# Message layers of a graph kernel: the `c` projection as two products of 128 stationary columns, from features that ScalarE keeps twice over

## Chip, cores and metric

The kernel runs on all 8 cores of one Trainium2 chip, each core on 16 of the 128 graphs. No core talks to another. The metric is the device time in microseconds (us) of the slowest core.

## What is computed

The input is `x` (128 graphs, 64 nodes, 128 features) and `adj` (128 graphs, 64 x 64). Four graph layers follow each other, each with a residual and a layer norm. The reference, cut to what matters here:

```python
# layer 0: two message rounds (l = 0, 1)
ai = einsum('bnd,od->bno', h, wi)          # projection "a"
aj = einsum('bnd,od->bno', h, wj)          # projection "c"
m = relu(ai[:, :, None, :] + aj[:, None, :, :] + b1[l])
m = einsum('bijd,od->bijo', m, w2[l]) + b2[l]
h = h + (m * adj_mask[..., None]).sum(axis=2)
# layer 1: attention over scores relu(pre) @ A2, softmax, aggregation
# layer 2: the same message form, then a layer norm of every message
h = relu(hi[:, :, None, :] + hj[:, None, :, :] + b1)
y = _layernorm(einsum('bijk,kl->bijl', h, W2) + b2, gamma, beta)
out = einsum('bij,bijh->bih', adj, y)
# layer 3: normalised graph convolution, relu
```

## The kernel before

A core holds its 16 graphs as 8 units of two graphs (`NU = 8`): a unit is 128 nodes x 128 features. The "near" stages do the message rounds by units `s`: 0 to 7 are the first round of layer 0, 8 to 15 the second (`NEAR_L0 = 16` ends them), and 16 to 23 the weighted sum of layer 2 (`l2b(s)`). Layer 1 and the forming and squaring of layer 2's messages (32 tiles) lie between units 15 and 16.

One unit goes over all engines. Every engine has its own instruction list, written out by hand, and the engines meet in semaphores:

- TensorE, `near_project` (line 362): `a` (line 373) is one product of the unit's features (stationary, 128 x 128) with `wi`. `c` (line 336, in `for_both_parities`) is wanted twice, in the partitions 0 to 63 and again in 64 to 127, for each of the two graphs. It is made by four products of 64 stationary columns (one graph's features) with `wj`, each into its half of the partitions. The features come from `x0_t` in units 0 to 7, from `xt_near` in 8 to 15 and from `xt2` in 16 to 23.
- ScalarE, `near_copy_ac`: takes `a` and `c` out of PSUM (`a_sb`, `c_neg`, `c_pos`).
- GpSimd, `near_split`: splits `a` + bias into three bf16 parts; SP's queue flattens them with DMAs into `spread`.
- TensorE, `near_spread` (line 408): spreads a tile of `a` over the partitions into a PSUM bank (`wide0`, `wide1`, `side`). A unit has eight such tiles, (k, b).
- VectorE, `near_form` (line 597): takes the maximum of that tile and `c_neg` into `pairs`, which frees the bank. From unit 6 on, in a "ring" unit (3 to 13 and 19 to 21), the last tile is formed by ScalarE and GpSimd instead (`near_copy_side`, line 420, `near_add`, line 430, `near_rectify`, line 440).
- TensorE, `near_weigh` (line 455): the sum products with the adjacency windows.
- The sums go over ScalarE (`near_copy_r`, line 548) and GpSimd (`near_select`) back to TensorE (`near_gather`, lines 470 and 472), ScalarE (`near_copy_rt`, line 555), TensorE (`near_output`, line 478), ScalarE (`near_copy_o`, line 560) and GpSimd (`near_join`).
- In units 8 to 15 the features come from the round before: `near_turn` (line 360) transposes them, and ScalarE's `near_copy_xt` (line 517) takes them out of PSUM, three units ahead.

TensorE's order in a unit is that of `near_pe`: four steps k. In step 1 it gives the sum product of the unit before, then the projection of unit s + 2 and the output product of unit s - 2; both stand in front of the next spread:

```python
            if k == 1 and s + 2 < last:
                near_project(pe, s + 2)
            if k == 1 and s - 2 >= first:
                near_output(pe, s - 2)
```

The projections of units 16 and 17 are made early, within layer 2's 32 tiles (`TILES + 8` and `TILES + 10`, products of line 1068, sums of line 1087). ScalarE's list there has a square (line 1075) for each half of a tile. Layer 3's products (line 1160) stand among the last units.

Of the kernel before, what the change touches and what calls it, by code (L numbers as in the profile page):

```python
# [25 lines left out]
P = 128  # L26
NB, N, D = 128, 64, 128
GB = NB // NCORES
NU = GB // 2
NG = 2  # L30
GU = NU // NG
CH = 512
TILES = 4 * GU
# [3 lines left out]
NEAR_L0 = 2 * NU  # L37
NEAR = 3 * NU
# [95 lines left out]
def maxed_through(s, k=3):  # L134

    return sum(tile[:2] <= (s, k) for tile in NEAR_DVE)


def pooled_through(s, k=3):

    return sum(tile[:2] <= (s, k) for tile in NEAR_POOL)
# [35 lines left out]
def after(eng, semaphore, count):  # L177

    if count > 0:
        eng.wait_ge(semaphore, count)  # L180


def program(nc, out, x_nodes, x_feats, adj_cross, adj_diag, adj_nodes_d, adj_rows_d,
# [3 lines left out]
    def sb(name, shape, dt=F32):  # L187
        return ctx.enter_context(nc.sbuf_tensor(name, shape, dt))
# [4 lines left out]
    def sems(prefix, names):  # L193
        return {nm: sem(f"{prefix}_{nm}") for nm in names.split()}

    with ctx:
# [3 lines left out]
        x0_t = sb("x0_t", [P, NU, P])  # L200
# [7 lines left out]
        xt2 = sb("xt2", [P, NU, P])  # L208
# [32 lines left out]
        a_sb = sb("a_sb", [P, 2, D])  # L241
        a_full = sb("a_full", [P, D])
        a_rest = sb("a_rest", [P, D])
        xt_near = sb("xt_near", [P, 4, P])
        r_sb = sb("r_sb", [P, 4, D])
        r_half = sb("r_half", [P, 2, D])
        r_own = sb("r_own", [P, 2, D])
# [36 lines left out]
        near_t, near_p = misc[:, 0:P], misc[:, P:4 * P]  # L284
# [5 lines left out]
        loaded = sems("loaded", "blocks_first block_of w0 w1 b1 rows cols ident sel x_nodes x_first x_feats blocks diag nodes adj_rows")  # L290
# [11 lines left out]
        near = sems("near", "t_filled xt_out ac_filled a_out c_out split flat0 flat1 windowed spreaded "  # L302
                            "maxed copied added rectified weighted r_out selected rt_filled rt_out o_filled o_out fin x_new")
        flat, flat_low = [near["flat0"], near["flat1"]], sem("flat_low")

        def flat_count(s):
# [5 lines left out]
        l2 = sems("l2", "staged lin_filled lin_out formed clipped relued y_filled squared scored std_out inverted weighed "  # L312
                        "turned blocks_out summed sum_out")
# [18 lines left out]
        def for_both_parities(bank, xt, mat):  # L332

            for b in range(2):
                for par in range(2):
                    m = nc.tensor.matmul(bank[par * N:(par + 1) * N, b * D:(b + 1) * D], xt[:, b * N:(b + 1) * N], mat,  # L336
                                         start=True, stop=True)
            return m


        def l2b(s):
            return s >= NEAR_L0

        def near_weights(s):
            return ((w[:, W1A, :], w[:, W1B, :], w[:, W2G, :]) if l2b(s) else
                    (w[:, WI0, :], w[:, WJ0, :], w[:, W2T0, :]) if s < NU else
                    (w[:, WI1, :], w[:, WJ1, :], w[:, W2T1, :]))

        def near_blocks(s):
            return (w_blocks if l2b(s) else adj_blocks)[:, s % NU, :]  # L350

        def near_xt(s):
            return xt2[:, s % NU, :] if l2b(s) else xt_near[:, s % 4, :] if s >= NU else x0_t[:, s, :]

        def near_turn(pe, s):

# [5 lines left out]
        def near_project(pe, s):  # L362

            wi, wj, _ = near_weights(s)
            if l2b(s):
                pe.wait_ge(l2["lin_out"], 3 * ((s % NU) // GU) + 1)
            elif s >= NU:
                pe.wait_ge(near["xt_out"], s - NU + 1)
            elif s in (0, 2):
                pe.wait_ge(loaded["x_feats" if s else "x_first"], 16)  # L370
            after(pe, near["rt_out"], s - 3)
            after(pe, near["c_out"], s)
            nc.tensor.matmul(near_p[:, 0:P], near_xt(s), wi, start=True, stop=True)  # L373
            for_both_parities(near_p[:, P:3 * P], near_xt(s), wj).then_inc(near["ac_filled"], 1)

        def near_bank(n):
            return (wide[0], wide[1], side)[NEAR_BANKS[n][0]]
# [55 lines left out]
        def near_rectify(act, s):  # L433

            if not near_by_pool(s, 3, 1):
                return
            m = NEAR_POOL.index((s, 3, 1))
            act.wait_ge(near["added"], m + 1)
            act.wait_ge(near["weighted"], 4 * s)
            nc.scalar.activation(pairs[:, pairs_slot(s, 3), 2 * CH:4 * CH], near_wide_a[:, m % 4, :], ACT.Relu) \  # L440
                .then_inc(near["rectified"], 1)
# [70 lines left out]

        def near_copy_xt(act, s):

            act.wait_ge(near["t_filled"], s - NU + 1)
            after(act, near["ac_filled"], s - 3)
            nc.scalar.copy(xt_near[:, s % 4, :], near_t).then_inc(near["xt_out"], 1)

        def near_copy_ac(act, s):
            act.wait_ge(near["ac_filled"], s + 1)  # L520
            after(act, near["split"], 5 * (s - 2) + 5)
            nc.scalar.copy(a_sb[:, s % 2, :], near_p[:, 0:P]).then_inc(near["a_out"], 1)  # L522
            after(act, near["maxed"], maxed_through(s - 4))
            after(act, near["added"], pooled_through(s - 4))
            after(act, near["rt_filled"], s - 3)
            src = near_p[:, P:3 * P].rearrange("p (b d) -> p b d", b=2)
            nc.scalar.mul(c_neg[:, s % 4], src, -1.0)
            nc.scalar.copy(c_pos[:, s % 4], src).then_inc(near["c_out"], 1)

        def near_window(act, s):  # L530

            if s == 0:
                act.wait_ge(consts, 1)
            if s in (0, 3):
                act.wait_ge(loaded["blocks" if s else "blocks_first"], 16)
            if l2b(s):
                act.wait_ge(l2["blocks_out"], 2 * ((s % NU) // GU) + 2)
            after(act, near["weighted"], 4 * (s - 3))
            dst = windows[:, s % 4].rearrange("p q (k c) -> p q k c", k=4)[:, :, :, 0:8]
            nc.scalar.copy(dst, near_blocks(s).rearrange("p (q k m) -> p q k m", q=4, k=4)) \  # L540
                .then_inc(near["windowed"], 1)
# [36 lines left out]
        def near_act_turn(act, s):  # L578
            near_rectify(act, s)
            if s - 1 >= (NEAR_L0 if l2b(s) else 0):  # L580
                near_copy_rt(act, s - 1)
            if NU <= s + 3 < NEAR_L0:
                near_copy_xt(act, s + 3)

        def near_form(s, k, b, v):
# [486 lines left out]
        def l2_square(act, tile, h):  # L1072
            act.wait_ge(l2["y_filled"], 2 * tile + h + 1)
            after(act, l2["scored"], tile - 1)
            nc.scalar.activation(squares[:, tile % 2, h, :], wide[h][:, :], ACT.Square, bias=cols[:, C_B2C:C_B2C + 1]) \  # L1075
                .then_inc(l2["squared"], 1)
# [43 lines left out]
        def l2_sum_act(act, g, bank):  # L1120
            act.wait_ge(l2["summed"], g + 1)
            nc.scalar.copy(node[:, group(g), SUM_W], bank[:, 0:GU]).then_inc(l2["sum_out"], 1)
# [301 lines left out]
        def _(act):  # L1424
# [6 lines left out]
            nc.scalar.copy(std[:, 0, 0:1], ones[:, :]).then_inc(table_in, 1)  # L1431
            near_copy_ac(act, 0)
            near_copy_ac(act, 1)
            for s in range(3):
                near_window(act, s)
            act.wait_ge(loaded["block_of"], 16)
# [63 lines left out]
            for tile in range(NG * TILES):  # L1500
                l2_square(act, tile, 0)
                relu_next = tile + 2 < NG * TILES and tile + 2 not in CLIPPED_BY_DVE
                if relu_next and tile >= 4:
                    l2_relu(act, tile + 2)
                if tile == 3:
                    l1_exp(act, 1)
                if tile == 6:
                    copy_blocks(act, l1, 1, misc)
                if tile == 8:
                    norm_std(act, 1, 1)  # L1510
                if tile == 10:
                    stage(act, 1, 1, xs2, l2["staged"])
                if 11 <= tile < 14:
                    l2_lin_act(act, 1, tile - 11)
                if tile == TILES + 1:
                    l2_std(act, 0)
                if tile == TILES + 6:
                    copy_blocks(act, l2, 0, misc)
                if tile == TILES + 8:
                    l2_sum_act(act, 0, misc)  # L1520
                if tile == TILES + 9:
                    near_copy_ac(act, NEAR_L0)
                if tile == TILES + 10:
                    near_window(act, NEAR_L0)
                if tile == TILES + 11:
                    near_copy_ac(act, NEAR_L0 + 1)
                if tile == TILES + 12:
                    near_window(act, NEAR_L0 + 1)
                if tile == TILES + 13:
                    near_window(act, NEAR_L0 + 2)  # L1530
                l2_square(act, tile, 1)
                if relu_next and tile < 4:
                    l2_relu(act, tile + 2)
# [206 lines left out]
```

## Time and profile before

| | us |
|---|---|
| median of 3 runs | 493.61 (491.53 to 495.49) |
| profiled execution | 494.29 |
| its span, slowest core | 492.5 |
| spans of the 8 cores | 486.2 to 492.5 |
| TensorE matmul busy | 437.3 (89%), 2666 instructions |
| TensorE weight load busy | 157.6 (32%) |
| VectorE busy | 393.1 (80%) |
| ScalarE busy | 247.6 (50%) |
| GpSimd busy | 219.0 (44%) |
| mean DMA rate | 16 GB/s |

The span runs from a core's first instruction to its last. Busy time is a sum over one engine; on TensorE, products are pipelined and overlap with weight loads. The granted clock is the share of full speed (2.4 GHz) that TensorE was given; half is 1.2 GHz. The chain of waits follows the end of the program back from each instruction to what released it; its pieces add up to the span.

### The profile page before, as it was taken

The page shows a single profiled execution, that of the slowest core. Times are in us where ns is not written, and L with a number is a line of the kernel's source. Part 1 is how long each engine was busy: PE and PEld are TensorE (multiplying, and loading weights), DVE is VectorE, ACT ScalarE, POOL GpSimd, SP SyncE. Part 2 cuts the span into 40 slices and gives each one's busy share as a digit, 9 for nine tenths or more (in the row PEclk, how much of TensorE's full clock was granted, in tenths as well). Part 3 has the DMA queues.
Part 4 walks back from the last instruction along what each step waited for, and adds up shares of the span by engine and source line. Part 5 has one row for each costly group of instructions (what it writes and reads, how often), then busy time and mean ns, then how long its engine had stood idle before and what let it go on. Part 6 is the DMA issues. An engine that isn't in the chain of part 4 may idle for free.

```text
span 492.5 us, 7295 instructions; the slowest of 8 cores (486.2 to 492.5 us)
## 1 busy us (share of the span) xinstructions
PE 437.3 (89%) x2666; PEld 157.6 (32%) x2666; DVE 393.1 (80%) x404; ACT 247.6 (50%) x444; POOL 219.0 (44%) x312
## 2 busy tenths in 40 slices
PE   2788999999997969789899989999999998998883
PEld 1123233333232324223233423333333322432232
DVE  5698899989989899879989372878555379899886
ACT  3013234555463247667686577666766533443323
POOL 1443489788785277968002000001014015698451
PEclk9997799999999999999999999999999999999995
DMA  5730000000000000000000000000000000000001
GB/s 96 202 116 7 13 11 8 16 11 11 17 8 9 1 1 2 1 0 1 0 1 0 1 0 1 1 0 1 1 0 8 9 4 12 11 9 15 4 0 43
DMA packets 12490, 8.06 MB, mean 16 GB/s; under 512 B 10272, under 2 KB 11296, under 8 KB 12456
## 3 DMA queue, kind: packets, MB, share of 16 engines
q1 hardware_dynamic: 11672, 6.20, 4.9%
q0 software_dynamic: 352, 1.08, 0.7%
q10 hardware_dynamic: 432, 0.33, 0.5%
q8 instruction: 21, 0.34, 0.3%
q14 instruction: 13, 0.11, 0.1%
HBM read 4.72 MB, written 0.52 MB: 11 GB/s over the span
## 4 chain that ended last, share of the span: by engine, by line
PE 54%; DVE 26%; issue 9%; ACT 5%; POOL 4%; DMA 2%; ACTq 0%; DVEq 0%; POOLq 0%
PE wide L1068 20%; DVE pairs L597 18%; PE sums_b L455 8%; PE wide L408 4%; PE sums_b L1087 3%; PE side L1087 3%; DVE pairs L853 3%; PE misc L336 2%; POOL pool_tile L865 2%; PE misc L373 2%; PE misc L478 2%; ACT pool_tile L1075 2%; DMA rows<-in_row_pack 2%; DVE pairs L1033 1%; PE side L408 1%
## 5 line engine op out<-in xcount | busy, mean ns | idle before, releaser
L597 DVE TENSOR_TENSOR pairs<-wide,c_neg 128x1024 f32<-128x1024 f32 x141 | 165.8, 1215 | 19.5 <-PE wide L408 18.4
L1068 PE MATMUL wide<-pairs,w 128*128 128x512 f32 x256 | 121.7, 609 | 1.4 <-ACT pool_tile L1075 1.2
L455 PE MATMUL sums_b<-pairs,windows 128*32 128x512 f32 x768 | 105.7, 624 | 0.9 <-DVE pairs L597 0.7
L1033 DVE TENSOR_TENSOR pairs<-p,q 128x2048 f32<-128x2048 f32 (+1 forms) x33 | 75.7, 2309 | 35.4 <-PE wide L1068 25.3
L1075 ACT ACTIVATE pool_tile<-wide,cols 128x1024 f32<-128x1024 f32 x64 | 70.9, 1114 | 39.2 <-PE wide L1068 38.6
L408 PE MATMUL wide<-spread,sel 64*128 64x512 bf16 x296 | 57.2, 400 | 20.2 <-DVE pairs L597 14.9
L1068 PEld LDWEIGHTS wide<-pairs,w 128*128 128x128 f32 x256 | 44.9, 189 | 70.2 <-issue 67.0
L597 DVE TENSOR_TENSOR pairs<-side,c_neg 128x1024 f32<-128x1024 f32 x40 | 48.7, 1217 | 18.2 <-PE side L408 18.2
L548 ACT ACTIVATE r_sb<-sums_b,block_of 128x128 f32<-128x128 f32 x92 | 26.3, 368 | 60.1 <-PE sums_b L455 60.1
L853 DVE TENSOR_TENSOR pairs<-p,wide 128x2048 f32<-128x2048 f32 x19 | 42.3, 2277 | 1.0 <-ACT wide L823 1.0
L865 POOL TENSOR_TENSOR pool_tile<-p,q 128x2048 f32<-128x2048 f32 x11 | 39.7, 3621 | 7.1 <-PE sums_b L882 3.7
L408 PEld LDWEIGHTS wide<-spread,sel 64*128 64x128 bf16 x296 | 13.7, 93 | 85.4 <-DVE pairs L597 55.2
L1110 POOL TENSOR_TENSOR weights<-inv_rows,adj_rows 128x512 f32<-128x512 f32 x2 | 2.6, 1292 | 84.2 <-DVE inv_rows L1104 84.2
L620 POOL TENSOR_TENSOR a_full<-a_sb,rows 128x128 f32<-128x128 f32 x23 | 14.4, 624 | 56.6 <-ACT a_sb L522 56.5
L632 POOL TENSOR_TENSOR r_half<-r_sb 128x256 f32<-128x256 f32 x23 | 16.8, 730 | 46.9 <-issue 33.9
L555 ACT COPY rt_sb<-misc 128x128 f32<-128x128 f32 x24 | 6.4, 267 | 57.4 <-PE misc L472 57.4
L430 POOL TENSOR_TENSOR pool_tile<-pool_tile,c_pos 128x1024 f32<-128x1024 f32 x11 | 26.0, 2367 | 13.4 <-ACT pool_tile L420 13.4
L1051 ACT ACTIVATE pairs<-pairs 128x2048 f32<-128x2048 f32 x16 | 30.4, 1903 | 1.5 <-DVE pairs L1033 1.5
L455 PEld LDWEIGHTS sums_b<-pairs,windows 128*32 128x32 f32 x768 | 15.5, 109 | 30.5 <-issue 26.3
L870 ACT ACTIVATE pool_tile<-pool_tile 128x2048 f32<-128x2048 f32 x11 | 21.0, 1908 | 3.3 <-POOL pool_tile L865 3.2
L408 PE MATMUL side<-spread,sel 64*128 64x512 bf16 x88 | 17.5, 394 | 2.2 <-DVE pairs L597 1.9
L675 POOL TENSOR_SCALAR f_sums<-rows,node 128x128 f32<-128x128 f32 x32 | 19.1, 603 | 0.6
(201 smaller groups left out, 555.1 us busy)
## 6 DMA issues: line engine op xcount, KB each, us to landing
spread<-parts SPq DMA_DIRECT2D x142, 16.0 KB
w<-in_mats SPq DMA_DIRECT2D x1, 768.0 KB, 9.4
rows<-in_row_pack SPq DMA_DIRECT2D x1, 640.0 KB, 7.6
adj_rows<-in_adj_rows_d POOLq DMA_DIRECT2D x1, 512.0 KB, 4.2
adj_loops<-in_adj_diag POOLq DMA_DIRECT2D x1, 512.0 KB, 5.3
x<-in_x_nodes SPq DMA_DIRECT2D x1, 512.0 KB, 8.6
x_t<-in_x_feats SPq DMA_DIRECT2D x1, 384.0 KB, 8.1
adj_blocks<-in_adj_cross SPq DMA_DIRECT2D x1, 320.0 KB, 5.8
```

What stands on the lines that cost most here:

```text
L408: m = nc.tensor.matmul(near_bank(n)[:, h * CH:(h + 1) * CH], sel[of_half, b, :], spread[of_half, s % 2, k * CH:(k + 1) * CH], start=True, ...
L430: nc.gpsimd.tensor_tensor(at, at, c_pos[:, s % 4].unsqueeze(2).to_broadcast([P, 2, 4, D]), ALU.add) \
L455: m = nc.tensor.matmul(near_sums[32 * q:32 * q + 32, :], windows[:, s % 4, q, 32 * k:32 * k + 32], pairs[:, pairs_slot(s, k), at * CH:(at ...
L548: m = nc.scalar.activation(r_sb[:, e, :], near_sums[:, e * D:(e + 1) * D], ACT.Copy, scale=block_of[:, e:e + 1])
L597: nc.vector.tensor_tensor(pairs[:, pairs_slot(s, k), b * 2 * CH:(b + 1) * 2 * CH].rearrange("p (h i d) -> p h i d", h=2, d=D), near_bank(n ...
L853: nc.vector.tensor_tensor(tile_out(forms[:, form_slot("l1", g, n), :]), a, c, ALU.max).then_inc(l1["formed"], 1)
L865: nc.gpsimd.tensor_tensor(tile_out(pool_tile[:, m % 2, :]), a, c, ALU.subtract).then_inc(l1["pooled"], 1)
L1033: nc.vector.tensor_tensor(out_of[:, rows_of], a[:, rows_of], c[:, rows_of], ALU.add) \
L1051: nc.scalar.activation(slot, slot, ACT.Relu).then_inc(l2["relued"], 1)
L1068: m = nc.tensor.matmul(wide[h][:, c * CH:(c + 1) * CH], w[:, W2C, :], forms[:, form_slot("l2", tile), (2 * h + c) * CH:(2 * h + c + 1) * C ...
L1075: nc.scalar.activation(squares[:, tile % 2, h, :], wide[h][:, :], ACT.Square, bias=cols[:, C_B2C:C_B2C + 1]) \
L1087: m = nc.tensor.matmul(scores[g][32 * q:32 * q + 32, :], window_mean[:, 31 - t:63 - t], squares[:, tile % 2, q // 2, (q % 2) * CH:(q % 2 + ...
```

## The change

`xt_near` doubles in width: each graph's 64 feature columns stand in it twice in a row. `near_copy_xt` writes it for all units from 2 on (before: units 8 to 15 alone), from PSUM (`near_t`), `x0_t` or `xt2`. From unit 2 on `near_project` makes `c` with two products of 128 stationary columns, one for each graph; `a` reads the middle 128 columns of the same tile. Units 0 and 1 keep the old form. TensorE waits for `xt_out` in place of the linear stage's semaphore; ScalarE takes over those waits. The new copies of units 16, 17 and 18 are put into layer 2's ScalarE list by hand.

```diff
-        xt_near = sb("xt_near", [P, 4, P])
+        xt_near = sb("xt_near", [P, 4, 2 * P])
...
+        def near_turned(s):
+            return near_t if NU <= s < NEAR_L0 else (xt2 if l2b(s) else x0_t)[:, s % NU, :]
...
         def near_project(pe, s):
-            if l2b(s):
-                pe.wait_ge(l2["lin_out"], 3 * ((s % NU) // GU) + 1)
-            elif s >= NU:
-                pe.wait_ge(near["xt_out"], s - NU + 1)
-            elif s in (0, 2):
-                pe.wait_ge(loaded["x_feats" if s else "x_first"], 16)
+            if s == 0:
+                pe.wait_ge(loaded["x_first"], 16)
+            after(pe, near["xt_out"], s - 1)
             after(pe, near["rt_out"], s - 3)
             after(pe, near["c_out"], s)
-            nc.tensor.matmul(near_p[:, 0:P], near_xt(s), wi, start=True, stop=True)
-            for_both_parities(near_p[:, P:3 * P], near_xt(s), wj).then_inc(near["ac_filled"], 1)
+            if s < 2:
+                nc.tensor.matmul(near_p[:, 0:P], x0_t[:, s, :], wi, start=True, stop=True)
+                for_both_parities(near_p[:, P:3 * P], x0_t[:, s, :], wj).then_inc(near["ac_filled"], 1)
+                return
+            nc.tensor.matmul(near_p[:, 0:P], xt_near[:, s % 4, N:N + P], wi, start=True, stop=True)
+            for b in range(2):
+                m = nc.tensor.matmul(near_p[:, (b + 1) * P:(b + 2) * P], xt_near[:, s % 4, b * P:(b + 1) * P], wj,
+                                     start=True, stop=True)
+            m.then_inc(near["ac_filled"], 1)
...
         def near_copy_xt(act, s):
-            act.wait_ge(near["t_filled"], s - NU + 1)
+            if l2b(s):
+                act.wait_ge(l2["lin_out"], 3 * ((s % NU) // GU) + 1)
+            elif s >= NU:
+                act.wait_ge(near["t_filled"], s - NU + 1)
+            elif s == 2:
+                act.wait_ge(loaded["x_feats"], 16)
             after(act, near["ac_filled"], s - 3)
-            nc.scalar.copy(xt_near[:, s % 4, :], near_t).then_inc(near["xt_out"], 1)
+            nc.scalar.copy(xt_near[:, s % 4, :].rearrange("p (b r n) -> p b r n", b=2, r=2),
+                           near_turned(s).rearrange("p (b n) -> p b n", b=2).unsqueeze(2).to_broadcast([P, 2, 2, N])) \
+                .then_inc(near["xt_out"], 1)
...
-            if NU <= s + 3 < NEAR_L0:
+            if s + 3 < (NEAR if l2b(s) else NEAR_L0):
                 near_copy_xt(act, s + 3)
...
             near_copy_ac(act, 1)
+            near_copy_xt(act, 2)
...
+                if tile == TILES + 7:
+                    near_copy_xt(act, NEAR_L0)
+                    near_copy_xt(act, NEAR_L0 + 1)
...
+                if tile == TILES + 14:
+                    near_copy_xt(act, NEAR_L0 + 2)
```

## Rows read from the trace of the kernel before

**Rows 1.** The cores: span and mean granted clock, two of eight.
```profile
core 0: 486.2 us, clock 0.984
core 1: 492.5 us, clock 0.974
```

**Rows 2.** Chain of waits, unit 7, then the next projection: start us, us, what.
```profile
90.20 0.42 PE misc L373 x2
90.62 0.59 PE misc L336 x8
91.21 0.42 PE misc L478 x2
91.63 0.34 PE side L408 x2
...
99.18 0.42 PE misc L373 x2
```

**Rows 3.** Line 597, 80 to 150 us: idle before it, until: us, times.
```profile
  PE wide L408: 4.8, 5
  PE side L408: 2.9, 3
```

**Rows 4.** Two stretches: length, then busy us (instructions) by engine, PEclk, DMA.
```profile
28.00:40.00 12.00, 10.87 (x85) 4.06 (x81) 12.00 (x13) 3.79 (x15) 5.73 (x16) 1.00 0.08 17
60.00:80.00 20.00, 18.68 (x145) 6.45 (x145) 20.00 (x19) 6.36 (x22) 17.82 (x25) 1.00 0.06 13
```

**Rows 5.** Chain of waits, among the last units: layer 3's products.
```profile
468.52 0.42 PE misc L478 x2
468.94 0.89 PE side L1160 x8
```

**Rows 6.** Chain of waits, layer 2's message stage.
```profile
361.98 0.22 PE misc L373 x2
362.20 0.59 PE misc L336 x8
362.79 1.91 PE wide L1068 x4
...
380.92 3.63 PE wide L1068 x8
```

**Rows 7.** Chain of waits, unit 0, the projection of unit 2.
```profile
17.54 0.72 PE misc L373 x2
18.26 1.05 PE misc L336 x8
```

**Rows 8.** VectorE in order of time: start, us, instruction [idle before, releaser].
```profile
19.89 1.23 DVE L597 TENSOR_TENSOR pairs<-wide,c_neg 128x1024 f32<-128x1024 f32 x1 [0.76 <-PE wide L408]
...
55.93 2.36 DVE L597 TENSOR_TENSOR pairs<-wide,c_neg 128x1024 f32<-128x1024 f32 x2 [1.74 <-PE wide L408]
```

**Rows 9.** TensorE in order of time, unit 17.
```profile
409.05 0.39 PE L408 MATMUL wide<-spread,sel 64*128 64x512 bf16 x2 [0.54 <-DVE pairs L597]
```

**Rows 10.** Chain of waits, units 16, 18 and 21.
```profile
399.47 0.59 PE misc L336 x8
...
418.85 0.59 PE misc L336 x8
...
447.35 0.59 PE misc L336 x8
```

**Rows 11.** Groups by form: line, count, busy us, mean ns, idle before.
```profile
L528 ACT COPY c_pos<-misc 128x256 f32<-128x256 f32 x24 | 9.3, 386 | 0.0
```

**Rows 12.** ScalarE in order of time: unit 7, then layer 2.
```profile
95.76 0.27 ACT L517 COPY xt_near<-misc 128x128 f32<-128x128 f32 x1
...
359.11 1.11 ACT L1075 ACTIVATE pool_tile<-wide,cols 128x1024 f32<-128x1024 f32 x1 [1.50 <-PE wide L1068]
...
395.53 1.12 ACT L1075 ACTIVATE pool_tile<-wide,cols 128x1024 f32<-128x1024 f32 x1 [1.12 <-PE wide L1068]
```

**Rows 13.** GpSimd in order of time, unit 7.
```profile
97.23 2.37 POOL L430 TENSOR_TENSOR pool_tile<-pool_tile,c_pos 128x1024 f32<-128x1024 f32 x1 [1.49 <-ACT pool_tile L420]
```

More of the change, by code:

```diff
@@ L350, in near_blocks @@
             return (w_blocks if l2b(s) else adj_blocks)[:, s % NU, :]
-        def near_xt(s):
-            return xt2[:, s % NU, :] if l2b(s) else xt_near[:, s % 4, :] if s >= NU else x0_t[:, s, :]
+        def near_turned(s):
+            return near_t if NU <= s < NEAR_L0 else (xt2 if l2b(s) else x0_t)[:, s % NU, :]
         def near_turn(pe, s):
```

## The prediction

> **What bounds the kernel.** I read the cores first [rows 1]. The profiled core, the slowest, has a span of 492.5 us at a mean granted clock of 0.974; another core of its die, with the same instructions, needs 486.2 us at 0.984. The profiled execution took 494.29 us, so 1.8 us lie around the span; the median of the runs is 493.61 us, 0.7 us less. All terms below are of this execution and are taken off either figure alike.
>
> Next came the chain of waits, because TensorE (89% of the span) and VectorE (80%) are both full on average, and an average doesn't say which of them ends a unit. The changed instructions, lines 373 and 336, turn up in the chain [rows 2]. The reader should follow that stretch as a loop of one unit of a message layer. VectorE has just freed a PSUM bank. TensorE then does a sum product, the projection of the unit two ahead (0.42 us for `a`, 0.59 us for `c`), the output product (0.42 us) and a spread (0.34 us), all without a gap, and only then can VectorE go on; the next projection starts at 99.18 us, 8.98 us after this one. VectorE has one tile in hand in the meantime and runs dry. Asking the form line (597) for its waits between 80 and 150 us gives 5 + 3 waits of 4.8 + 2.9 us [rows 3]: eight waits of 0.97 us, one in each of the units 6 to 13, always behind the projection. In those units VectorE forms seven tiles of eight (GpSimd adds the eighth), so it has time to lose. In units 4 and 5 it forms all eight and is busy for the whole of 60 to 80 us [rows 4]; there a faster TensorE brings nothing. The same full VectorE stands at 28 to 40 us [rows 4].
>
> So the projection is on the path where VectorE idles behind it, and off it where VectorE is full. What the change is worth is TensorE's time in the projection, times the number of units in which it is on the path.
>
> **TensorE's side of the change.** In the table of the chain each fp32 product counts as two passes (x2), so the `c` projection is x8 now and x4 after. Fewer passes is not in itself less time: the four products of 64 columns write two different halves of the partitions, and the 0.59 us of eight passes is 0.07 us each. What must be priced is a pass of 128 columns against it, at the same 128 moving columns. The row closest in shape is in layer 3 [rows 5]: after a spread, an output product (x2) takes 0.42 us, and the eight passes of 128 x 128 that follow it take 0.89 us, 0.111 us each. The first two carry the first weight load and the change of tiling from the spread; every further one costs 0.111 us as long as the tiling stays 128 x 128. This also says where today's time goes: two products of 128 columns cost 0.42 us whenever the tiling changes behind them (projection `a`, output), not 0.22.
>
> With the change, `a`, `c` and output are one run of eight passes of the same tiling: 0.42 + 6 x 0.111 = 1.09 us, against 0.42 + 0.59 + 0.42 = 1.43 us [rows 2]. Gain 0.34 us a unit. Where no output product follows (units 0, 1, 16 and 17), the run is six passes: 0.42 + 4 x 0.111 = 0.86 against 1.01, gain 0.15 us, because the change of tiling behind it stays. In layer 2's message stage the two early projections of units 16 and 17 stand between products of 128 columns [rows 6]. Today `a` takes 0.22, `c` 0.59, and the four passes behind it 1.91 us, where an eightfold group takes 3.63, so 3.63 - 1.91 = 1.72 for four passes with no change ahead. After: 6 x 0.111 + 1.72 = 2.39 against 2.72, gain 0.33 us.
>
> Now the places, counted in the chain (22 projections are changed; the first two of the kernel stay as they are):
> - Units 6 to 13: eight, all behind a 0.97 us wait [rows 3]. The gain is smaller than the wait, so VectorE still idles 0.63 us and the whole gain counts: 8 x 0.34 = 2.72 us. After the wait VectorE works without a break until the next one, its banks filled from TensorE's now earlier work, so nothing shifts back.
> - Unit 3: VectorE waits 1.74 us behind the projection [rows 8]: 0.34 us.
> - Unit 0: the same products still take nearly twice as long, 0.72 + 1.05 us now, 0.72 + 4 x 0.222 = 1.61 after (0.222 is twice 0.111) [rows 7], and a wait of VectorE of 0.76 us behind it [rows 8]: 0.16 us.
> - Units 1, 2, 4, 5: VectorE is full [rows 4]: nothing. Unit 17: the next spread waits 0.54 us for VectorE as it is [rows 9]: nothing.
> - The two early projections of layer 2: 2 x 0.33 = 0.66 us. TensorE has no gap there.
> - Unit 16: in the chain, no output behind it [rows 10]: 0.15 us.
> - Units 18 to 21: in the chain, first and last of four shown [rows 10]: 4 x 0.34 = 1.36 us.
>
> Sum: 2.72 + 0.34 + 0.16 + 0.66 + 0.15 + 1.36 = 5.39 us.
>
> **ScalarE's side.** The copy `near_copy_xt` now writes 256 columns, where the row of today's (128 to 128) has 0.27 us [rows 12]; a 256-column copy out of PSUM, `c_pos`, takes 0.386 us [rows 11]. No row shows a copy that reads its source twice over. Its bounds are 0.27 us (it costs by what it reads) and 0.77 us (two copies of 0.386); I take 0.39, the row with the same output. Eight such copies grow by 0.12 us and fourteen are new. None is on the path, and for each I name the cover:
> - In the units, the copy starts at 95.76 us [rows 12] for a projection that starts at 99.18 us at the earliest [rows 2], over 3 us later. Behind it on ScalarE stands the copy of the side tile for GpSimd's tile; GpSimd then still has 1.49 us of idle time in that unit [rows 13], so neither a longer copy nor a unit 0.34 us shorter makes GpSimd the bound.
> - Two copies for units 16 and 17 stand before the last square of their tile. Behind that square ScalarE waits 1.50 us for TensorE, until 359.11 us [rows 12], and TensorE's sum product that reads it comes after the same product. So 1.50 us cover 0.5 to 1.5 us of copies; an excess would hold TensorE up by as much.
> - The copy for unit 18 falls into a wait of 1.12 us for TensorE [rows 12].
> - The first copy (unit 2) waits for the features' transfer, with three window copies behind it on ScalarE. Today TensorE's projection reads those features at 17.54 us and the chain shows no transfer ahead of it [rows 7], and the first sum product, which needs the windows, comes later still.
>
> No DMA is added or moved; SP's and GpSimd's queues keep their order. The projection's wait on the linear stage (layer 2) moves to ScalarE, where it has long been met. The new wait of TensorE on `xt_out` is the same kind that units 8 to 15 have today, with no visible gap ahead of line 373.
>
> **Forecast.** 493.61 - 5.39 = 488.2 us (488.9 on the profiled execution's own scale), 1.1% less.
>
> **Rivals.**
> The run of 128 columns breaks. Today the `a` product and the output product are separated; in the new run the output product carries a wait on `rt_out` in the middle. If TensorE then doesn't load ahead, the run falls apart there and one more gap of about 0.42 - 0.22 = 0.20 us stays, leaving 0.14 us in each of 17 places: 2.5 us, 491.1 us. For it: only the output product's row ends a run today. Against it: in [rows 5] the output product is followed by products with a wait of their own, and the pitch stays at 0.111. Half of it gives 489.6 us.
>
> The clock takes it back. Core 1 lost 6.3 us to its neighbour at 0.010 less mean clock [rows 1]. One more such stretch on the slowest core (TensorE has less to do in each unit) would cost up to 5 us: about 493 us. Against it: the unit shrinks with TensorE's work, 0.34 of 9.0 us each, so its busy share stays.
>
> Slower: weight loads of 128 columns are not hidden. The `a` projection's two passes take 0.42 us, 0.21 each [rows 2], which can be read as load plus stream, not as a change of tiling. Then `c` costs 4 x 0.21 = 0.84 against 0.59, a loss of 0.25 us in 17 places: 4.3 us, 497.9 us. It decides from 0.168 us a pass (1.01 us over the six passes of `a` and `c`). Against it: 0.111 over eight passes in [rows 5]. The Trainium skill, page TensorE: Matmul & The Clock Gate, section "The mechanism" of its part on packing small matmuls, states that a weight load overlaps running matmuls only when their row groups differ. All these products use the same 128 rows, so by that rule the time is this rival's. The trace does not agree: every pass of [rows 5] uses the same 128 rows, and the pitch is 0.111 us.
>
> The change does nothing where it stands, since VectorE's idle time is set by something else: then 493.6 us. It would need a second bound ending within the 0.97 us; GpSimd's 1.49 us [rows 13] is the nearest that I find.
>
> **Chances and range.** Forecast 0.65; broken run 0.14; clock or a second bound 0.14; slower 0.07. A difference of about 1% is what a measurement of this kernel can tell from none. The forecast's sum, 1.1%, lies close to that line, so I put 0.56 of its 0.65 above it; the rest and the two middle rivals fall within 1%: 0.37. Slower by over 1%: the unhidden loads, 0.07. Range: below, every one of the 22 projections counts with 0.34 us (7.5 us, 486.1 us); above, the wholly broken run (491.1 us) and some of the clock's case. I give 486.0 to 491.8 us.
>
> **What would show it.** In the profile after: line 373 and the new `c` line in the chain with six passes in some 0.65 us and the output product behind them with 0.42 or less, 1.09 us in all; VectorE's eight waits at 0.63 us; units 6 to 9 8.64 us apart, not 8.98; units 4 and 5 unchanged; ScalarE busy about 6 us longer. It would be wrong if the six passes take over 1.0 us, if the waits shrink but GpSimd or a DMA turns up as VectorE's or TensorE's releaser, or if line 373 starts with a wait for ScalarE.

## The result, and the profile after

The changed kernel takes 489.19 us in the median, the kernel before 493.69 us in the runs beside it. The ratio is 0.9891, with a 95% interval of 0.9862 to 0.9921: 5.4 us less, somewhere between 3.9 and 6.8 us. One of the six runs of the changed kernel took 531.82 us, with the granted clock near 0.84 on four cores, and the ratio leaves it out. The forecast was 488.2 us, from a sum of 5.39 us.

| us | before | after |
|---|---|---|
| median | 493.69 | 489.19 |
| profiled execution | 494.29 | 489.58 |
| span of its slowest core | 492.5 | 487.7 |
| median of the eight cores' spans | 487.3 | 482.4 |
| TensorE busy, matmuls | 437.3, x2666 | 432.1, x2578 |
| ScalarE busy | 247.6 | 250.8 |

The first part of the page after, then three of its cores (cf. [rows 1]):

```profile
PE 432.1 (89%) x2578; PEld 158.1 (32%) x2578; DVE 393.3 (81%) x404; ACT 250.8 (51%) x458; POOL 220.1 (45%) x312
```

```profile
core 2: 487.7 us, clock 0.968
...
core 5: 482.2 us, clock 0.985
...
core 7: 481.3 us, clock 0.986
```

In the code after, the projection stands in lines 374 (`a`) and 376 (`c`), the output product in 482, the spread in 412, the form in 608, the sum product in 459, ScalarE's copy in 526. The chain of waits after, in one of the units 6 to 13 (start us, us, what; cf. [rows 2]):

```profile
92.46 0.42 PE misc L374 x2
92.87 0.45 PE misc L376 x4
93.32 0.22 PE misc L482 x2
93.54 0.34 PE wide L412 x2
...
93.91 0.03 DVE pairs L608
```

Six passes of the projection take 0.87 us and the output product 0.22: 1.09 us for the run, where [rows 2] has 1.43. Only the first two passes still cost 0.42. VectorE's side of the same place, first its instruction there in order of time, then its waits between 80 and 150 us (seven begin in that window now, each of 0.63 us; cf. [rows 3], 0.97 us each):

```profile
93.91 1.22 DVE L608 TENSOR_TENSOR pairs<-wide,c_neg 128x1024 f32<-128x1024 f32 x1 [0.63 <-PE wide L412]
```

```profile
  PE wide L412: 2.5, 4
  PE side L412: 1.9, 3
```

A unit's length is best read from ScalarE's copy of the sums, a group of which begins once in each unit. Core 2 in order of time, before, then after:

```profile
84.96 1.14 ACT L548 ACTIVATE r_sb<-sums_b,block_of 128x128 f32<-128x128 f32 x4 [2.09 <-PE sums_b L455]
93.94 1.14 ACT L548 ACTIVATE r_sb<-sums_b,block_of 128x128 f32<-128x128 f32 x4 [2.10 <-PE sums_b L455]
```

```profile
83.88 1.14 ACT L559 ACTIVATE r_sb<-sums_b,block_of 128x128 f32<-128x128 f32 x4 [2.09 <-PE sums_b L459]
92.52 1.14 ACT L559 ACTIVATE r_sb<-sums_b,block_of 128x128 f32<-128x128 f32 x4 [2.10 <-PE sums_b L459]
```

8.98 us a unit before, 8.64 after. Measured by these copies and by the first and last product of layer 2's tiles, a core's span falls into pieces that are equal on all cores wherever the clock is undisturbed. Their medians over the eight cores of the one profiled execution of each kernel, in us (the second column is the nine periods that follow unit 4's sums):

```
kernel          to unit 4   9 units   to layer 2   its products   to unit 22   end     span
before            67.10      81.92      78.91        165.05         70.12      24.20   487.28
after             66.32      79.24      80.28        164.38         68.63      24.28   482.43
e1_copies_only    66.91      81.93      79.47        165.07         70.14      24.22   487.68
e3_all_halves     66.69      78.73      80.49        165.05         68.53      24.32   483.45
e5_output_halves  66.50      80.41      78.93        164.37         69.42      24.34   484.32
e6_later_before   66.14      77.66      78.92        165.07         68.65      24.19   481.43
e4_later          67.01      75.64      80.35        164.38         67.84      24.25   479.48
e2_a_halves       65.78      80.33      78.49        165.05         69.13      24.22   483.36
e7_halves_later   66.69      75.38      80.15        165.05         67.84      24.38   479.81
e8_copies_twice   66.91      79.23      80.45        164.38         68.64      24.22   483.84
```

So the gain lies where the sum put it: 2.68 us in units 6 to 13, 0.67 in layer 2's products, 1.49 in units 16 to 21. The first and third pieces scatter between cores of one kernel (65.0 to 72.2 and 78.4 to 80.0 us before), so that a difference of one microsecond in them says nothing of the change by itself.

### The profile page after: what moved, and what is told of

The parts are those of the page before. It is cut to its first block, busy times and chain, and to the rows that moved or that the text cites. A ratio compares the mean times of both kernels' runs of the same rounds, so it can differ in the third digit from the quotient of the medians.

```text
span 487.7 us, 7142 instructions; the slowest of 8 cores (481.3 to 487.7 us)
## 1 busy us (share of the span) xinstructions
PE 432.1 (89%) x2578; PEld 158.1 (32%) x2578; DVE 393.3 (81%) x404; ACT 250.8 (51%) x458; POOL 220.1 (45%) x312
## 3 DMA queue, kind: packets, MB, share of 16 engines
q0 software_dynamic: 352, 1.08, 0.7%
## 4 chain that ended last, share of the span: by engine, by line
PE 52%; DVE 27%; issue 9%; ACT 5%; POOL 4%; DMA 2%; DVEq 0%; ACTq 0%; POOLq 0%
PE wide L1079 21%; DVE pairs L608 20%; PE sums_b L459 6%; PE wide L412 4%; PE side L1098 3%; PE sums_b L1098 3%; POOL pool_tile L876 3%; PE side L893 2%; PE sums_b L893 2%; PE misc L376 2%; ACT pool_tile L1086 2%; DVE pairs L1044 1%; DMA rows<-in_row_pack 1%; DVE pairs L864 1%; PE misc L374 1%
## 5 line engine op out<-in xcount | busy, mean ns | idle before, releaser
L459 PE MATMUL sums_b<-pairs,windows 128*32 128x512 f32 x768 | 102.3, 606 | 0.9 <-DVE pairs L608 0.7
L412 PE MATMUL wide<-spread,sel 64*128 64x512 bf16 x296 | 56.2, 392 | 21.5 <-DVE pairs L608 16.4
L1098 PE MATMUL side<-pool_tile,window_mean 128*32 128x512 f32 x128 | 17.3, 614 | 2.1 <-ACT pool_tile L1086 2.0
## 6 DMA issues: line engine op xcount, KB each, us to landing
w<-in_mats SPq DMA_DIRECT2D x1, 768.0 KB, 10.2
```

The source lines that it names most:

```text
L412: m = nc.tensor.matmul(near_bank(n)[:, h * CH:(h + 1) * CH], sel[of_half, b, :], spread[of_half, s % 2, k * CH:(k + 1) * CH], start=True, ...
L459: m = nc.tensor.matmul(near_sums[32 * q:32 * q + 32, :], windows[:, s % 4, q, 32 * k:32 * k + 32], pairs[:, pairs_slot(s, k), at * CH:(at ...
L1098: m = nc.tensor.matmul(scores[g][32 * q:32 * q + 32, :], window_mean[:, 31 - t:63 - t], squares[:, tile % 2, q // 2, (q % 2) * CH:(q % 2 + ...
```

## The experiments

Ratios are against the kernel before in the same set of runs (its medians 493.83 us in the first set, e1 to e4, and 493.68 in the second, e5 to e8). "The run" is projection plus output product in the chain of units 6 to 13.

**e1_copies_only: the copies without the new products.** From the kernel after:

```diff
-            for b in range(2):
-                m = nc.tensor.matmul(near_p[:, (b + 1) * P:(b + 2) * P], xt_near[:, s % 4, b * P:(b + 1) * P], wj,
-                                     start=True, stop=True)
-            m.then_inc(near["ac_filled"], 1)
+            for_both_parities(near_p[:, P:3 * P], xt_near[:, s % 4, N:N + P], wj).then_inc(near["ac_filled"], 1)
```

> The changed kernel with one part undone: ScalarE still keeps the features twice over and TensorE still waits for those copies, but c is again four products of 64 stationary columns, read from the same tile. Theory (the whole gain is TensorE's, from two changes of tiling a unit that fall away; ScalarE's copies are covered): as slow as the kernel before, 493.7 us, within 1 us; projection and output in the chain 0.42 + 0.59 + 0.42 us again and eight waits of VectorE of 0.97 us each between 80 and 150 us. Rival (the copies cost something that the gain of the changed kernel hides): over 495 us, with a wait for ScalarE ahead of the a product or more idle time on GpSimd's chain. Rival (the earlier features, not the form of the products, brought the gain): near 489 us.

493.49 us, ratio 0.9986 (0.9968 to 1.0005). The chain is that of before again:

```profile
95.03 0.42 PE misc L374 x2
95.45 0.59 PE misc L336 x8
96.04 0.42 PE misc L479 x2
```

The pieces that the change shortened are those of before again, layer 2's products too (165.07 us). The wider and the fourteen new copies cost nothing that can be measured, and the whole gain sits in the products.

**e8_copies_twice: twice the copies.** From the kernel after; each copy is made a second time, first into a spare tile in bf16 that nothing reads:

```diff
+        xt_spare = sb("xt_spare", [P, 4, 2 * P], BF16)
...
-            nc.scalar.copy(xt_near[:, s % 4, :].rearrange(...), ...) \
-                .then_inc(near["xt_out"], 1)
+            for dst in (xt_spare[:, s % 4, :], xt_near[:, s % 4, :]):
+                m = nc.scalar.copy(dst.rearrange(...), ...)
+            m.then_inc(near["xt_out"], 1)
```

> The changed kernel with each of ScalarE's 22 copies of features made twice, first into a spare tile that nobody reads: some 0.3 to 0.4 us more of ScalarE in each unit, 0.7 us more at the two early copies. Theory (the copies are covered everywhere by at least 1 us): as the changed kernel, 489.3 us, within 1 us. Rival (ScalarE's copy is close to the path, so that GpSimd's tile or layer 2's squares are held up): 0.3 us in 12 units and 0.5 us in layer 2, 493 us.

488.69 us, ratio 0.9905 (0.9873 to 0.9938), and the unit stays at 8.64 us, the run at 0.42 + 0.45 + 0.22, layer 2's products at 164.38 us. The 22 additional copies take 0.38 to 0.41 us each, as long as the others, although they write half the bytes. The cover that the prediction named for the copies holds even for twice the work.

**e2_a_halves: the first change of tiling taken away, with more passes.** From the kernel before; `a` as two products of 64 stationary columns, so that it has the tiling of `c`:

```diff
-            nc.tensor.matmul(near_p[:, 0:P], near_xt(s), wi, start=True, stop=True)
+            for half in range(2):
+                rows_of = slice(half * N, half * N + N)
+                nc.tensor.matmul(near_p[rows_of, 0:P], near_xt(s)[:, rows_of], wi, start=True, stop=True)
```

> The kernel before with one edit: the a projection, too, is made by products of 64 stationary columns, two for the two halves of the partitions. A unit's a and c are then one run of the same tiling, six pairs of passes, with no copies of features and with more passes (14 instead of 12 with the output product). Theory (what costs is the change of tiling): a and c take 0.59 + 2 x 0.109 = 0.81 us instead of 1.01, the output product 0.42 as before; VectorE's eight waits shrink from 0.97 to 0.77 us; 0.2 us in some 14 places, 2.8 us, so 490.9 us. Rival (what counts is the number of passes or of instructions, which the change cut from 12 to 8): not faster than before, 493.7 us or up to 2 us more.

```profile
92.84 0.37 PE misc L375 x4
93.21 0.44 PE misc L336 x8
93.65 0.42 PE misc L480 x2
```

490.79 us, ratio 0.9930 (0.9903 to 0.9957). The run has fourteen passes instead of twelve and is 0.20 us shorter, 1.23 against 1.43. The eight passes of `c`, 0.59 us in [rows 2], take 0.44 behind four passes of their own tiling: 0.15 us of the 0.59 had been the change of tiling.

**e3_all_halves: everything in halves, sixteen passes, no new copies.** As e2, and the output product in halves too:

```diff
-            nc.tensor.matmul(near_t, rt_sb[:, s % 2, :], near_weights(s)[2], start=True, stop=True) \
-                .then_inc(near["o_filled"], 1)
+            for half in range(2):
+                rows_of = slice(half * N, half * N + N)
+                m = nc.tensor.matmul(near_t[rows_of, :], rt_sb[:, s % 2, rows_of], near_weights(s)[2],
+                                     start=True, stop=True)
+            m.then_inc(near["o_filled"], 1)
```

> The kernel before with a, c and the output product all made by products of 64 stationary columns: one run of eight pairs of passes (16 passes, twice the changed kernel's 8) in one tiling, no copies of features. Theory: 0.59 + 4 x 0.109 = 1.03 us instead of 1.43, VectorE's eight waits 0.57 us; 12 units x 0.40 us plus 0.2 in unit 16, nothing at layer 2's two early projections (the products around them have 128 columns, so both changes stay), less some 0.2 us at the end, where the last output follows products of 128 columns: about 4.8 us, 488.9 us, like the changed kernel. Rival (number of passes): four passes more a unit, slower than before, 494 to 496 us.

```profile
95.26 0.37 PE misc L375 x4
95.63 0.44 PE misc L336 x8
96.07 0.22 PE misc L482 x4
```

488.04 us, ratio 0.9904 (0.9877 to 0.9932): with twice the passes of the kernel after, and none of its new copies, it is as fast in the total, and its run is even 0.06 us shorter (1.03 us; nine units in 78.73 us). What is paid for is not the pass but the change of tiling. The one place where it gains nothing is layer 2's products (165.05 us), where the entry into halves stood ahead of `c` and now stands ahead of `a`.

**e5_output_halves: one change of tiling put back.** From the kernel after, the output product alone in halves, with e3's second edit.

> The changed kernel with the output product made by two products of 64 stationary columns: c keeps its new form, but one change of tiling is put back, now between c and the output product. Theory (a change of tiling within the run costs 0.15 us): a and c 0.42 + 0.45, output 0.37 us as for the a product in halves, 1.24 us in all instead of 1.09; eight waits of VectorE of 0.78 instead of 0.63 us; 12 or 13 units x 0.15 us, 1.8 us, 491.2 us beside 489.3 for the changed kernel. Rival (the new form of c is what gains, whatever stands behind it): 489.3 us.

```profile
95.05 0.42 PE misc L374 x2
95.47 0.45 PE misc L376 x4
95.92 0.37 PE misc L484 x4
```

```profile
84.53 1.14 ACT L562 ACTIVATE r_sb<-sums_b,block_of 128x128 f32<-128x128 f32 x4 [2.09 <-PE sums_b L459]
93.32 1.14 ACT L562 ACTIVATE r_sb<-sums_b,block_of 128x128 f32<-128x128 f32 x4 [2.09 <-PE sums_b L459]
```

The run grows by 0.15 us to 1.24, the period from 8.64 to 8.79 us (second fence, core 2; nine units 80.41 us), VectorE's wait from 0.63 to 0.78. The total of 487.75 us, ratio 0.9895 (0.9854 to 0.9937), doesn't show it: 491.2 was expected. The loss that the pieces show against the kernel after is 1.17 us in the nine units and 0.79 in layer 2's, while that total's interval is 4.1 us wide. The pieces also show a part of the loss given back: layer 1, which the edit doesn't touch, is 1.35 us shorter than in the kernel after (78.93 against 80.28 us), by the clock, as told among the rivals below. The slowest core scatters on top of that. The median span of all cores, over the runs that the ratios use, is 484.5 us in e5 and 483.2 us after, so that e5 is slower by that measure. From here on I go by the period.

**e4_later and e6_later_before: the place of the products.** VectorE's wait comes after the run because the run stands in front of the spread that releases VectorE. Both experiments leave the products as they are (e4 those of after, e6 those of before) and, in the ring units, give them one step later, between that step's two spreads, so that its first spread no longer stands behind them:

```diff
+        def near_products(pe, s, first, last):
+            if s + 2 < last:
+                near_project(pe, s + 2)
+            if s - 2 >= first:
+                near_output(pe, s - 2)
...
             if near_ring(s):
+                if k == 2:
+                    near_products(pe, s, first, last)
                 near_spread(pe, s, two)
...
-            if k == 1 and s + 2 < last:
-                near_project(pe, s + 2)
-            if k == 1 and s - 2 >= first:
-                near_output(pe, s - 2)
+            if k == 1 and not near_ring(s):
+                near_products(pe, s, first, last)
```

> The changed kernel with one thing moved: in the ring units TensorE gives the next spread first and then the projection and output products (in step 2, between its two spreads) instead of both ahead of it. Theory (VectorE idles 0.63 us a unit because the spread stands behind 1.09 us of products while VectorE has one tile in hand): the wait goes, the products run under VectorE's next tile, and the unit falls from 8.64 us to TensorE's own work, about 8.2 to 8.3 us: 0.35 to 0.45 us in 11 or 12 units, 4 to 5 us, 484.5 to 485.5 us. Rival (TensorE is the bound of the unit already, so a wait only changes its place): a wait of about 0.6 us turns up at another spread of the unit, and the time stays within 1 us of 489.2.

> The kernel before with nothing but the later place of the projection and output products (behind the next spread, in the ring units), c still four products of 64. If the wait of VectorE behind the products and the changes of tiling are two costs that add up, the unit becomes TensorE's own work, 0.34 us longer than with the changed products (8.28 us there, so 8.62 us here against 8.98): 12 units x 0.36 us, 4.3 us, 489.4 us. If the later place was worth its time only because TensorE had got shorter, the time stays at 493.7 us. If it hides the whole of the products (VectorE then bounds the unit), it comes near 484 us, and the change of the c products would be worth nothing in this order.

e4: 482.98 us, ratio 0.9781 (0.9759 to 0.9803), the fastest version here and 1.5 us below the least that was expected (484.5), though the period is the expected one. e6: 485.85 us, ratio 0.9845 (0.9809 to 0.9881), 3.6 us better than the 489.4 expected. VectorE's waits in e4 between 80 and 150 us (core 5), then four lines of its chain, which has no VectorE between 84 and 104 us any more, then ScalarE's copies of the sums on core 2, and at the end the same copies in e6:

```profile
  PE wide L412: 1.3, 5
  PE side L412: 0.2, 1
```

```profile
93.67 0.32 PE wide L412 x2
94.00 0.42 PE misc L374 x2
94.42 0.45 PE misc L376 x4
94.86 0.22 PE misc L482 x2
```

```profile
84.24 1.14 ACT L565 ACTIVATE r_sb<-sums_b,block_of 128x128 f32<-128x128 f32 x4 [1.54 <-PE sums_b L459]
92.53 1.14 ACT L565 ACTIVATE r_sb<-sums_b,block_of 128x128 f32<-128x128 f32 x4 [1.63 <-PE sums_b L459]
100.73 1.14 ACT L565 ACTIVATE r_sb<-sums_b,block_of 128x128 f32<-128x128 f32 x4 [1.54 <-PE sums_b L459]
```

```profile
91.20 1.14 ACT L554 ACTIVATE r_sb<-sums_b,block_of 128x128 f32<-128x128 f32 x4 [1.54 <-PE sums_b L455]
99.73 1.14 ACT L554 ACTIVATE r_sb<-sums_b,block_of 128x128 f32<-128x128 f32 x4 [1.54 <-PE sums_b L455]
```

In e4 the unit is now TensorE's own work, 8.29 and 8.20 us (third fence). That is also why e4 doesn't get the whole 0.63 us of the wait. e6 did better than expected in two ways. Its period is 8.54 us in units 6 to 9 (8.62 was expected), and 8.55 us in the next three, where before it is 9.17: VectorE does 0.2 us of statistics there, which now lie beside TensorE too. And layer 2's units gain as much as with the change (68.65 us). The two ideas add up for the most part, 1.1% and 1.6% against 2.2% together. In the nine units, layer 2's products and the units of layer 2, the change is worth 4.8 us, the order 5.7 and both together 9.2, 1.3 us less than the sum: in the new order the change is worth 2.0 us in the nine units instead of 2.7. VectorE's waits between 80 and 150 us are down to 1.5 us in e4, which suggests that it is close to being the bound itself; no experiment tests this.

**e7_halves_later: the best place with halves.** Kernel e3 with e6's order, no new copies.

> The kernel before with a, c and output all as products of 64 stationary columns and the later place of the three: no copies of features, both gains. In the units it should be 0.06 us a unit ahead of the changed products in the later place (1.03 against 1.09 us), behind it by 0.33 us at each of layer 2's two early projections, so 483 us, within 1 us of it. Should TensorE's larger count of instructions matter (16 passes a unit instead of 8), it would be slower than that by over 1 us.

```profile
94.74 0.37 PE misc L375 x4
95.11 0.44 PE misc L336 x8
95.55 0.22 PE misc L482 x4
```

483.71 us, ratio 0.9805 (0.9770 to 0.9839), not to be told from e4. Nine units take 75.38 us against 75.64 in e4: 0.26 us less, about half of what a run shorter by 0.06 us in each of eight units was expected to give; layer 2's products give 0.67 us back (165.05). The same speed is thus to be had without a wider tile and without ScalarE's new copies.

Not tried: to let the product itself read the features twice over, instead of a copy. No run here shows whether that can be done.

## Why the prediction was right, and where not

**The path and the waits: as predicted.** The places in which the gain counts were read from [rows 3] as waits of VectorE behind the projection. They shrank from 0.97 to 0.63 us, by the run's 0.34. Units 4 and 5, where VectorE is full [rows 4], gave nothing: the period there is 9.05 us in both kernels.

**The run of the same tiling: as predicted.** 0.42 + 6 x 0.111 was the sum, 0.42 + 0.45 + 0.22 = 1.09 us is the chain. e2, e3 and e5 now show the mechanism that the prediction only read from [rows 5]. The twelve passes of [rows 2] are worth 0.11 us for each pair of 64 columns or each pass of 128, 0.88 us together; on top lie three entries into another tiling: 0.20 at the start, 0.15 from `a` to `c` (e2 takes it away, e5 puts such a one back), 0.20 from `c` to the output. The change removes the last two: 0.35 us. The Trainium skill, page TensorEngine Tiling (Array Packing), section "Key Properties", says that changing the tiling mode drains TensorE. The trace agrees as far as a price goes: each change costs 0.15 to 0.20 us here.

**Layer 2's products: as predicted.** 2 x 0.33 us was the term, 0.67 us is measured. The chain after there (cf. [rows 6]):

```profile
359.26 0.22 PE misc L374 x2
359.48 0.45 PE misc L376 x4
359.93 1.72 PE wide L1079 x4
```

1.72 us for four passes with no change ahead is the number that had been worked out. **Units 16 to 21:** 0.15 + 1.36 = 1.51 forecast, 1.49 measured; in unit 18 the chain (cf. [rows 10]) shows the same 1.09 us:

```profile
414.89 0.42 PE misc L374 x2
415.31 0.45 PE misc L376 x4
415.75 0.22 PE misc L482 x2
```

**Unit 0: nearly.** `c` takes 0.85 us after 1.05 [rows 7], and VectorE's wait went from 0.76 [rows 8] to 0.56: 0.20 us where the sum had 0.16, since four passes there are 0.85, not 0.89:

```profile
16.84 0.72 PE misc L374 x2
17.56 0.85 PE misc L376 x4
```

**Unit 3: the step that failed.** The prediction booked 0.34 us on the wait of 1.74 us in [rows 8]. That wait belonged to core 1, the slowest, and to it alone. Here are the windows 45 to 60 us of the kernel before, core 1 and then core 2 (length, busy us by engine, PEclk, DMA share, GB/s), and VectorE's one waiting instruction on core 2:

```profile
45.00:60.00 15.00, 14.66 (x88) 5.47 (x88) 10.72 (x11) 3.02 (x12) 4.45 (x9) 0.69 0.05 11
```

```profile
45.00:60.00 15.00, 14.19 (x112) 5.17 (x116) 14.74 (x15) 4.89 (x20) 9.30 (x14) 1.00 0.07 16
```

```profile
46.03 1.23 DVE L597 TENSOR_TENSOR pairs<-side,c_neg 128x1024 f32<-128x1024 f32 x1 [0.26 <-PE side L408]
```

TensorE of core 1 had a granted clock of 0.69 over that window: it was at the lower level of 1.2 GHz (a granted clock of 0.50) from 44.0 to 54.3 us, just up to this wait, and VectorE waited for a TensorE that had fallen behind. Cores 3 and 6, which had a shorter such stretch at 42 us, show waits of up to 0.85 and 1.08 us that end between 44 and 48 us. On core 2, at a clock of 1.00, VectorE is busy for 14.74 of the 15 us and has a single wait, of 0.26 us; the kernel after has the same one there. So the term is nothing on a core with a full clock. Without it, and with unit 0 at 0.20, the sum is 5.1 us; the pieces give 2.68 + 0.67 + 1.49 + 0.20 = 5.04. The measured interval holds both.

**The total: closer than the terms, and in part by luck.** 5.39 us were forecast and the ratio gives 5.4, but 0.34 of the forecast was void, and the clock took 1.4 us back, which the sum did not have (see the rivals). That leaves 5.04 - 1.4, some 3.7 us. The median span of all cores, over the runs that the ratios use, fell by 4.2 to 4.4 us (from 487.4 and 487.6 us in the two sets of the kernel before to 483.2). The rest of the 5.4 us shows on the slowest cores alone. What confirms the prediction are the pieces, not the closeness of the total.

**ScalarE's copies: as predicted in length, not in busy time.** A copy was taken at 0.39 us between bounds of 0.27 and 0.77. Measured are 0.38 to 0.41 us, the time of a copy with the same output, though the source has only 128 columns, each taken twice:

```profile
L526 ACT COPY xt_near<-xt 128x256 f32<-128x256 f32 x8 | 3.2, 409 | 0.0
L526 ACT COPY xt_near<-misc 128x256 f32<-128x256 f32 x8 | 3.0, 378 | 0.0
L526 ACT COPY xt_near<-x_t 128x256 f32<-128x256 f32 x6 | 2.5, 411 | 0.0
```

ScalarE's busy time grew by 3.2 us only (247.6 to 250.8), where about 6 were forecast. Eight copies grown by 0.11 and fourteen new ones of 0.41 are 6.6 us of durations, but ScalarE's records overlap where one follows the other without a gap: the four copies of a unit's sums above take 1.14 us together, at 0.37 us of one. The sum of durations overstates the busy time.

**The rivals.** The run doesn't break at the output product's wait: it takes 0.22 us, not 0.42. (Its price was also reckoned wrongly: only 13 of the 17 places have an output product, so that 5.39 - 13 x 0.20 = 2.8 us would have been left.) Unhidden weight loads of 128 columns would make `c` 0.84 us; it takes 0.45, and again every pass uses the same 128 rows. A second bound didn't appear: all of VectorE's waits between 80 and 150 us still end with a spread of TensorE. The clock's rival is the one with something in it. The time at the lower level of TensorE's clock, from each core's clock record without the tail, is 3.4 us in the median of the cores before, 10.2 after, 12.0 in e4 and 5.1 in e1. It falls into layer 1, whose piece is 78.91 us before and 80.28 after, though cores without it have 78.4 us in both. So of the gain of 5 us some 1.4 were given back in the profiled executions. It is no accident of single executions. The mean granted clock over all cores and all runs that the ratios use is 0.980 and 0.981 in the two sets of the kernel before, 0.981 in e1 and e2 and 0.982 in e5 and e6, but 0.977 after, 0.978 in e3 and e4, 0.977 in e7 and 0.976 in e8. The pieces go with it: layer 1 takes 80.15 to 80.49 us in the five kernels of lower clock and 78.49 to 79.47 us in the others. The five are those whose run takes 1.03 or 1.09 us, wherever it stands; in the others it takes 1.23 us or more. It doesn't go with the total: e6 is faster than the kernel after and keeps the higher clock, and e4 is the fastest and has the lower one. So this rival came true in part, and the prediction's argument against it didn't keep it off: TensorE's busy share did stay, at 89% of the span. Why a shorter run brings the lower level into layer 1 stays open.

## What to carry to other kernels

Count the changes of tiling between neighbouring fp32 products on TensorE, not their passes: one change cost 0.15 to 0.20 us here, nearly as much as two passes (0.22), and to split an operand in halves to keep the tiling was as good as to merge halves with the help of copies. Before making work on the path smaller, ask whether it must stand in front of the instruction that the waiting engine needs: giving the same products one step later was worth 1.6% where shrinking them was worth 1.1%, and both together 2.2%. A wait that a profile shows on its slowest core is to be looked up on a second core, with the granted clock beside it, before a gain is booked on it. And a total that comes out as forecast is to be taken apart all the same: here one term was void and a loss had been left out.

## What the runs showed of the hardware that was not expected

- A period within the kernel repeats to 0.01 us over the cores, and over kernels with the same run (8.98 us before and in e1, 8.64 us after and in e8), while the interval of a ratio of totals is 1.8 to 4.1 us wide (0.0037 in e1, 0.0083 in e5, of 493.7). e5's 0.15 us a unit is plain in the first and lost in the second. The mean granted clock over all cores told kernels apart as well (0.980 to 0.982 against 0.976 to 0.978).
- Half-clock stretches of TensorE fell on different cores in each profiled execution and cost the slowest core up to 5 us: 487.7 us on core 2 after, against 482.4 us in the median of the cores, and 492.5 against 487.3 before. The maximum over eight cores can hide a change of this size.
- Halves aren't dearer: four products of 64 stationary columns (eight passes) take 0.44 us in e2, two products of 128 columns (four passes) 0.45 us after. Two passes of 64 columns cost as much as one of 128, 0.11 us.
